# A graph attention layer: one round per group on TensorE, fixed slots, counts loaded ten at a time, rescaling on VectorE

### What is the reference?

```python
h_src, h_dst = nfeats[src], nfeats[dst]
e = leaky_relu(concat([h_src, h_dst, efeats]) @ W_attn + b_attn)[:, 0]   # one score per edge
m = concat([h_src, efeats], -1) @ W_ne                                   # one message per edge
ex = exp(e - segment_max(e, dst)[dst])
alpha = ex / segment_sum(ex, dst)[dst]
z = segment_sum(alpha[:, None] * m, dst)
out = relu(concat([nfeats, z], -1) @ W_out)
return layernorm(x + out)
```

### What was edited?

TensorE turns both halves of a tile's weights and multiplies them in the same round, from a slot known when the program is built, into one bank of `psG`; ScalarE copies both halves out in one instruction. VectorE takes over the rescaling of `acc` and adds with three operations on both blocks at once: a product of the sums with the two `half` columns, an addition, a multiplication by `alpha`. The lag goes from three windows to two, and a slot is freed by TensorE after its own tile. Each engine loads the counts of ten tiles at once, and the copies of registers into registers are gone. One exponential (`psE`), `wa_v` and the shares lie in PSUM. SyncE stores the scores of tile t-7 in the step in which it loads the edge rows of tile t (t-5 before), and VectorE's wait for the scores' store before it makes the next scores is gone.

```diff
-LAG = 3
-BEHIND = 2
+LAG = 2
+LEAD = 3
...
-        alpha = sb("alpha", [P, LAG + 1, 2])
+        alpha = sb("alpha", [P, 2])
+        picked = sb("picked", [P, 2, 3])
...
+        psE = ps("psE", [P, ST])
         psS = ps("psS", [P, ST])
         psT = ps("psT", [P, 2, 512])
-        psG = ps("psG", [P, 2, 512])
-        psR = ps("psR", [P, 512])
+        psG = ps("psG", [P, 512])
         psM = ps("psM", [P, 512])
-        wa_v = wa[:, :].rearrange("p (k f) -> p k f", f=F)[:, 0:3:2, :]
-        xT_y = psM[:, 0:P]
-        y_out = psM[:, P:2 * P]
+        wa_v = psM[:, 0:2 * F].rearrange("p (k f) -> p k f", f=F)
...
-                t, n, r = RING * k + s, RING * k + (s - RING + LAG + 2), (s + LAG) % 2
+                t, n, r = RING * k + s, RING * k + (s - RING + LEAD), (s + LEAD) % 2
...
-                sp.wait_ge(v_free[s], k + (1 if s >= RING - BEHIND else 0))
+                sp.wait_ge(v_free[s], k)
                 load_ef(t, s)
...
-            def weights_out(G, i):
-                act.wait_ge(tr[i], G)
-                act.wait_ge((agg_half, agg_done)[i], G)
-                nc.scalar.copy(pT[:, i, :], psT[:, i, :]).then_inc(pt[i], 1)
-            def rescale(G):
-                bb = act.snap(block_of[LAG], min_val=0, max_val=NB - 1)
-                sl = act.snap(slots[LAG], min_val=0, max_val=LAG)
-                act.wait_ge(lowf_in, 16)
-                act.wait_ge(merged, G)
-                for i in range(2):
-                    row = accv[:, bass.ds(bb + i, 1), :].rearrange("p a f -> p (a f)")
-                    last = nc.scalar.mul(row, row, alpha[:, bass.ds(sl, 1), i])
-                last.then_inc(scaled, 1)
-            def pass_on():
-                act.reg_mov(spare, act.snap(slots[LAG]))
-                for i in range(LAG, 0, -1):
-                    act.reg_mov(block_of[i], act.snap(block_of[i - 1]))
-                    act.reg_mov(slots[i], act.snap(slots[i - 1]))
-                act.reg_mov(slots[0], act.snap(spare))
-                act.reg_add(g, g, 1)
+            def weights_out():
+                act.wait_ge(tr[1], g)
+                nc.scalar.copy(pT[:, :, :], psT[:, :, :]).then_inc(pt[1], 1)
             def supertile(k, s, ahead):
                 t = RING * k + s
-                act.reg_mov(low_block, act.snap(coming[0]))
-                act.reg_mov(count, act.snap(coming[1]))
-                first = act.snap(low_block, min_val=0, max_val=NB - 1)
-                windows = act.snap(count, min_val=1, max_val=NB)
+                windows = act.snap(coming[s], min_val=1, max_val=NB)
                 if ahead:
                     act.wait_ge(d_in[s % 2], 16 * (RING // 2 * k + s // 2) + 16)
                 else:
                     act.wait_ge(d_in[s % 2], 16 * (t // 2) + 32)
                 with act.Fori(0, windows) as w:
-                    G = act.snap(g)
-                    act.reg_mov(block_of[0], first + w)
                     act.wait_ge(lowf_in, 16)
                     nc.scalar.activation(nbias[:, :], nidbias[:, bass.ds(t, 1)], ACT.Identity, bias=wshift[:, bass.ds(w, 1)]).then_inc(nbias_done, 1)
-                    act.wait_ge(nbias_done, G)
+                    act.wait_ge(nbias_done, g)
                     nc.scalar.activation(psS[:, :], dbc[:, s % 2, :], ACT.Square, bias=nbias[:, 0:1], scale=FAR).then_inc(sq_done, 1)
-                    weights_out(G, 1)
-                    rescale(G)
-                    act.wait_ge(nn_done, G)
+                    weights_out()
+                    act.wait_ge(nn_done, g)
                     nc.scalar.activation(ebias[:, :], wnode[:, :], ACT.Identity, bias=nn[:, 0:1], scale=-1.0).then_inc(ebias_done, 1)
-                    act.wait_ge(lowf_in, 16)
-                    act.wait_ge(ebias_done, G)
-                    nc.scalar.activation(alpha[:, bass.ds(act.snap(slots[0], min_val=0, max_val=LAG), 1), :].rearrange("p a k -> p (a k)"),
-                                         half[:, bass.ds(t, 1), :].rearrange("p a k -> p (a k)"), ACT.Exp, scale=ebias[:, 2:3])
-                    nc.scalar.activation(zs[:, :], um[:, :], ACT.Exp, bias=ebias[:, 1:2], scale=SLOPE)
+                    act.wait_ge(ebias_done, g)
+                    nc.scalar.activation(alpha[:, :], half[:, bass.ds(t, 1), :].rearrange("p a k -> p (a k)"), ACT.Exp, scale=ebias[:, 2:3])
+                    nc.scalar.activation(psE[:, :], um[:, :], ACT.Exp, bias=ebias[:, 1:2], scale=SLOPE)
                     nc.scalar.activation(zb[:, :], um[:, :], ACT.Exp, bias=ebias[:, 0:1]).then_inc(e_done, 1)
-                    weights_out(G, 0)
-                    pass_on()
-                if ahead:
-                    act.load(coming, trip[0:1, bass.ds(2 * t + 2, 2)])
+                    act.reg_add(g, g, 1)
+            def counts(k):
+                act.load(coming, trip[0:1, bass.ds(2 * RING * k, 2 * RING)].rearrange("a (t k) -> a t k", k=2)[:, :, 1])
...
-            def merge(G):
-                tb = dve.snap(tile_of[LAG], min_val=0, max_val=NT - 1)
-                bb = dve.snap(block_of[LAG], min_val=0, max_val=NB - 1)
-                bk = dve.snap(bank[0], min_val=0, max_val=1)
-                dve.wait_ge(scaled, G)
-                dve.wait_ge(agg_done, G)
-                for i in range(2):
-                    row = accv[:, bass.ds(bb + i, 1), :].rearrange("p a f -> p (a f)")
-                    last = nc.vector.scalar_tensor_tensor(row, psG[:, bass.ds(bk, 1), 0:AW].rearrange("p a f -> p (a f)"), half[:, bass.ds(tb, 1), i], row, ALU.mult, ALU.add)
-                last.then_inc(merged, 1)
-            def weigh(G):
-                dve.wait_ge(e_done, G)
-                dve.wait_ge(tr[1], G)
-                nc.vector.tensor_tensor(e1[:, :], zb[:, :], zs[:, :], ALU.max).then_inc(mx_done, 1)
+            shares = psE[:, 0:2 * AW].rearrange("p (k w) -> p k w", k=2)
+            def offsets():
+                return (dve.snap(block_of[0], min_val=0, max_val=NB - 1), dve.snap(tile_of[2], min_val=0, max_val=NT - 1),
+                        dve.snap(block_of[2], min_val=0, max_val=NB - 1), dve.snap(block_of[1], min_val=0, max_val=NB - 1))
+            def weigh():
+                dve.wait_ge(e_done, g)
+                nc.vector.tensor_tensor(e1[:, :], zb[:, :], psE[:, :], ALU.max).then_inc(mx_done, 1)
+            def share_out(tb):
+                dve.wait_ge(agg_done, g)
+                nc.vector.tensor_tensor(shares, psG[:, 0:AW].unsqueeze(1).broadcast_to((P, 2, AW)),
+                                        half[:, bass.ds(tb, 1), :].rearrange("p a k -> p (a k)").unsqueeze(2).broadcast_to((P, 2, AW)), ALU.mult).then_inc(merged, 1)
+            def merge(bb):
+                dve.wait_ge(merged, g)
+                nc.vector.tensor_tensor(accv[:, bass.ds(bb, 2), :], accv[:, bass.ds(bb, 2), :], shares, ALU.add).then_inc(added, 1)
+            def rescale(bb):
+                dve.wait_ge(added, g)
+                nc.vector.tensor_tensor(accv[:, bass.ds(bb, 2), :], accv[:, bass.ds(bb, 2), :], alpha[:, :].unsqueeze(2).broadcast_to((P, 2, AW)), ALU.mult)
             def pass_on():
                 for i in range(LAG, 0, -1):
-                    dve.reg_mov(tile_of[i], dve.snap(tile_of[i - 1]))
-                    dve.reg_mov(block_of[i], dve.snap(block_of[i - 1]))
-                dve.reg_mov(spare, dve.snap(bank[0]))
-                dve.reg_mov(bank[0], dve.snap(bank[1]))
-                dve.reg_mov(bank[1], dve.snap(spare))
+                    dve.reg_mov(tile_of[i], tile_of[i - 1])
+                    dve.reg_mov(block_of[i], block_of[i - 1])
+                dve.reg_add(block_of[0], block_of[0], 1)
                 dve.reg_add(g, g, 1)
-            def supertile(k, s, left):
+            def supertile(k, s, left, y_steps=None):
                 t = RING * k + s
                 s2, k2 = (s + 2) % RING, k + (s + 2) // RING
                 r = s % 2
-                dve.reg_mov(low_block, dve.snap(coming[0]))
-                dve.reg_mov(count, dve.snap(coming[1]))
-                first = dve.snap(low_block, min_val=0, max_val=NB - 1)
-                windows = dve.snap(count, min_val=1, max_val=NB)
+                dve.reg_mov(block_of[0], coming_block[s])
                 dve.reg_mov(tile_of[0], t)
-                scored = 16 * (RING // 2 * k + s // 2) + 16
-                with dve.Fori(0, windows) as w:
-                    G = dve.snap(g)
-                    dve.reg_mov(bn, first + w)
-                    b = dve.snap(bn, min_val=0, max_val=NB - 1)
-                    dve.reg_mov(block_of[0], b)
+                dve.reg_mov(scored, 16 * (RING // 2 * k + s // 2) + 16)
+                with dve.Fori(0, coming_count[s]):
+                    b, tb, bb, bb1 = offsets()
                     ts = bass.ds(t, 1)
-                    dve.wait_ge(node_set, G)
+                    weigh()
+                    dve.wait_ge(node_set, g)
+                    nc.vector.tensor_tensor(picked[:, :, :], node[:, bass.ds(b, 2), :],
```

(226 more changed lines are left out.)

18 lines of the change are left out of this document (5 added, 13 removed).

### What does the profiler show before the change?

How to read it: one execution, slowest core, us unless ns; L and a number is a source line. 1 busy time by engine, 2 the same in 40 slices (tenths; PEclk the granted TensorE clock), 3 DMA queues, 4 the chain that set the end, 5 groups by cost and what they waited for, 6 DMA issues and landing times.

```text
span 4930.7 us, 65300 instructions
## 1 busy us (share of the span) xinstructions
PE 2114.4 (43%) x10260; PEld 1955.9 (40%) x10261; DVE 2651.0 (54%) x5260; ACT 2266.8 (46%) x4123; POOL 3298.5 (67%) x3149
## 2 busy tenths in 40 slices
PE   0444444444444444444444444444444444444446
PEld 0444444443343334433343333333433343334436
DVE  5555555555555555555555555555555555555557
ACT  0455454444444444444444444444444444444544
POOL 6566666666766666666666767776766666666651
PEclk8666666666666666666665666666666666666666
DMA  4444444444444444444444444444444444444441
GB/s 113 122 128 129 129 129 129 129 133 130 126 139 129 131 130 134 132 121 126 131 138 128 129 129 137 131 129 129 134 127 131 135 129 131 127 129 138 131 119 52
DMA packets 409572, 628.94 MB, mean 128 GB/s; under 512 B 208412, under 2 KB 208796, under 8 KB 409332
## 3 DMA queue, kind: packets, MB, share of 16 engines
q1 hardware_dynamic: 296164, 519.51, 32.6%
q0 software_dynamic: 100096, 102.60, 11.7%
q10 hardware_dynamic: 13072, 4.80, 0.5%
HBM read 621.58 MB, written 4.81 MB: 127 GB/s over the span
## 4 chain that ended last, share of the span: by engine, by line
issue 29%; DVE 20%; another core or an unknown queue 18%; DVEq 15%; ACT 12%; ACTq 5%; PE 1%; POOL 0%
DVE u L636 5%; DVE e L705 4%; DVE prod L631 4%; DVEq L760 3%; ACT psS L506 2%; ACT pT L468 2%; DVEq L727 2%; ACT acc L478 2%; ACTq L520 2%; DVEq L698 2%; DVE acc L698 2%; ACT zs L515 1%; ACT zb L516 1%; DVEq L745 1%
## 5 line engine op out<-in xcount | busy, mean ns | idle before, releaser
L373 POOL DMA_INDIRECT V<-in_x_dram,srcs x3128 | 3273.2, 1046 | 1503.1 <-issue 907.3
L866 PE MATMUL psT<-ident,e 128*128 128x128 f32 x3136 | 831.1, 416 | 2757.7 <-DVE e L705 1561.1
L866 PEld LDWEIGHTS psT<-ident,e 128*128 128x128 f32 x3136 | 598.8, 217 | 2912.2 <-DVE e L705 1635.3
L872 PE MATMUL psG<-V,pT 128*128 x6288 | 1370.7, 390 | 0.0
L872 PEld LDWEIGHTS psG<-V,pT 128*128 128x128 f32 x6288 | 1316.9, 307 | 0.0
L468 ACT COPY pT<-psT 128x512 f32<-128x512 f32 x785 | 451.4, 575 | 1414.1 <-remote 1375.1
L631 DVE TENSOR_TENSOR prod<-V,wa 128x512 f32<-128x512 f32 x782 | 506.6, 689 | 589.3 <-issue 589.2
L705 DVE TENSOR_TENSOR e<-zb,zs 128x1024 f32<-128x1024 f32 x392 | 478.7, 1221 | 270.4 <-remote 197.2
L746 DVE CUSTOM_DVE_ANT_0 um<-ubc,psS 128x1024 f32<-128x1024 f32 x391 | 477.4, 1221 | 172.2 <-ACT psS L506 86.8
L636 DVE TENSOR_REDUCE u<-prod 128x8 f32<-128x1024 f32 x391 | 477.0, 1220 | 42.8 <-issue 8.0
L737 DVE TENSOR_SCALAR wnode<-node,half 128x3 f32 x391 | 92.5, 237 | 673.5 <-issue 457.1
(11 more groups left out here) (97 smaller groups left out, 618.6 us busy)
## 6 DMA issues: line engine op xcount, KB each, us to landing
ubc<-scores SPq DMA_DIRECT2D x391, 512.0 KB
dbc<-in_dst_dram SPq DMA_DIRECT2D x390, 512.0 KB
V<-in_edge_attr_dram SPq DMA_DIRECT2D x390, 256.0 KB
V<-in_x_dram,srcs POOLq DMA_INDIRECT x3128
scores<-u SPq DMA_DIRECT2D x391, 4.0 KB
srcs<-in_src_dram SPq DMA_DIRECT2D x390, 4.0 KB
out_dram<-y SPq DMA_DIRECT2D x12, 256.0 KB
xt<-in_x_dram ACTq DMA_DIRECT2D x6, 448.0 KB
```

What stands on the lines that cost most here:

```text
L373: nc.gpsimd.indirect_dma_start(Vx[0:n, s, j, 0:F], None, x[:, :], bass.IndirectOffsetOnAxis(ap=srcs[0:n, s, j:j + 1], axis=0)).then_inc(h_ ...
L866: last = nc.tensor.transpose(psT[:, i, j * P:(j + 1) * P], e1[:, :].rearrange("q (p j) -> q j p", j=J)[:, 4 * i + j, :], ident[:, :])
L872: last = nc.tensor.matmul(psG[:, bass.ds(bk, 1), 0:AW].rearrange("p a f -> p (a f)"), pT[:, i, j * P:(j + 1) * P], V[:, bass.ds(sv + XW * ...
```

### How long did it take before?

| | before |
|---|---|
| time, median of 3 | 4939.87 us |
| the profiled execution: time, span | 4932.51 us, 4930.7 us |
| granted TensorE clock, mean | 0.651 |
| TensorE matmuls, busy | 2114.4 us (43%) |
| VectorE, busy | 2651.0 us (54%) |
| ScalarE, busy | 2266.8 us (46%) |
| GpSimd, busy | 3298.5 us (67%) |
| DMA | 628.94 MB, mean 128 GB/s |
| chain that ended last | issue 29%, VectorE 20%, another core or an unknown queue 18%, VectorE's sequencer 15%, ScalarE 12% |

### What was expected?

The loop of VectorE, ScalarE and TensorE sets the pace, with the gathers as floor. 12.6 - 1.0 - 0.9 - 0.6 + 0.5 = 10.6 us a tile, taken as 11.6, gives 4560 us, range 4300 to 4880 us.

### What happened to the run time?

Slower: a run takes 5.3% more time than it did.

The changed kernel takes 5206.72 us (median of 9 runs, 5179.07 to 5230.99) against 4940.89 us: a ratio of 1.0527, with a 95% interval of 1.0499 to 1.0554. It is slower by 5.3%, where 4560 us were forecast.

A forecast was written before the change was run, and what follows sets the result against it.

The forecast's parts named there:

- the gathers as a floor beside the loop: GpSimd's gathers and their issue, about 10.7 us a tile, become the floor if the other engines' loop runs freely: some 4300 us.
- Register loads and moves, 1.0 us a tile: VectorE ahead of the products, idle 1.4 us a tile: loads by tens and missing moves gain 1.0 us a tile.
- The wait ahead of the additions, 0.9 us: VectorE ahead of its additions to acc: 0.9 us a tile idle, nearly all gone with the rescaling on VectorE.
- ScalarE's idle time as its program running late, 0.6 us back: ScalarE ahead of its copies, idle 3.9 us a tile: shorter code and one copy give back some 0.6 us.
- VectorE's three operations, 0.5 us more: VectorE's additions: two of 349 ns become three operations on twice the width, about 0.5 us more a tile.
- The way to slower, at 5150 us with a chance of 0.12: Copy ahead of ScalarE's bias: eight turns at low clock delay both exponentials over 0.5 us a tile; about 5150 us, slower 0.12.

### Why was the prediction wrong?

**The main cause.** While GpSimd's eight indirect gathers of a tile run, TensorE's results are held: the signals that tell the other engines of a finished turn or product come up to 14 us after the recorded end, most of them after the eighth gather. With the eight gathers of a tile as plain transfers of the same rows' size the changed kernel took 3517.3 us, with one gather of eight 3515.99 us, and with all eight 5206.72 us. The kernel before has this hold too; the change put it on the path, since turn, copy and product of a tile now stand in one row, with that copy ahead of ScalarE's exponentials, and the product frees the slot. A product that falls into the gathers is mostly done only when they are (127 of the 157 late products in the trace), only then is a slot free, and only then do the next gathers start. GpSimd's wait for a slot rose from 1.4 to 2.95 us a tile, by more than the 0.8 us that the gathers themselves got shorter. With the round split over two windows again and all else kept, the kernel took 4824.36 us, a ratio of 0.9802 to the kernel before: the one row of work is what turned a gain of about 2% into a loss of 5.3%. No run took its two parts, the place of the copy and the slot freed by the product, one without the other, so how much each costs is not shown.

**The step that failed: the gathers as a floor beside the loop.** The prediction took the gathers (10.7 us a tile) and the loop of the other engines for two separate limits and let the time come down towards the larger. The sum had no term for the one holding up the other. They are coupled through TensorE's held results: GpSimd's time for a tile is its gathers plus its wait for a slot that TensorE frees, 9.95 + 2.95 = 12.9 us in the steady part after, 10.7 + 1.4 = 12.1 us before. The gathers themselves got shorter, which no run here explains, and VectorE's savings came true in part, yet the wait grew by more than the gathers shrank.

**Register loads and moves, 1.0 us a tile: right, but off the path.** VectorE's idle time ahead of the products fell from 408.4 us over 289 tiles to 87.4 over 271, by 1.1 us a tile. With one gather of eight in both kernels it is on the path: this idle time goes from 1.1 to 0.3 us a tile, and the changed kernel takes 3515.99 us against 3807.61 us for the kernel before.

**The wait ahead of the additions, 0.9 us: wrong.** It did not go but took another form. VectorE now waits for the sums, 618.1 us over 393, 1.6 us each. With one gather of eight this wait is 0.0: it is the held product. In the kernel before, too, most of the 0.9 us was the hold: with one gather of eight it idles there for 72.7 us over 235 tiles, 0.3 us each.

**ScalarE's idle time as its program running late, 0.6 us back: wrong.** This is the misread wait behind the failed step: the prediction took 3.9 us a tile ahead of ScalarE's copies for slow code, and it is TensorE's held turns. Fewer instructions were loaded, 233 packets on the queue that brings them before and 15 after. Yet ScalarE's idle time ahead of its copies rose, from 1160.4 us over 288 tiles (first line, the kernel before) to 2022.3 over 272 (from 1000 to 4500 us; busy us, mean ns | idle before, releasers):

```profile
L468 ACT COPY pT<-psT 128x512 f32<-128x512 f32 x577 | 332.1, 575 | 1160.4 <-remote 1133.9 <-issue 23.4 <-PE psG L872 2.9
...
L456 ACT COPY pT<-psT 128x1024 f32<-128x1024 f32 x272 | 275.3, 1012 | 2022.3 <-remote 1040.7 <-PE psT L830 771.8 <-issue 209.8
```

The profile calls its end remote because the turn that it waits for is recorded as finished up to 14 us before its signal comes. With one gather of eight the changed kernel waits 662.2 us over 258 tiles there, 2.6 us each, and none of it is remote.

**VectorE's three operations, 0.5 us more: right.** They take 437 + 426 + 430 ns against two of 349, 0.6 us a tile.

**The way to slower, at 5150 us with a chance of 0.12: the right place, the wrong reason.** It said that the copy ahead of ScalarE's bias, the small operation that both exponentials need, might hold them up by over 0.5 us a tile, since eight turns are long at the low clock. The copy does hold the bias, for 3.3 us a tile on average (from the end of `nn`, VectorE's minimum, to the bias; 0.57 before). But with one gather of eight the same eight turns at a granted clock of 0.674 hold nothing: the bias waits for `nn` alone. So the length of the turns was not the reason, and that 5150 us lies close to the measured 5206.72 us is luck.

### What carries over to other kernels?

A long idle time that ends "remote", behind a TensorE instruction that is recorded as done, was TensorE's own lateness here: set its signals' times beside the other queues' work before calling it a program that runs late. Where indirect gathers on GpSimd run most of the time, keep TensorE's results at least one window ahead of their use (4824.36 us with the round over two windows, 5206.72 us in one), and let no gather wait for a product that the gathers before it hold up. What coincides with a stall is only a suspect: the broadcasts moved with every late turn, and an eighth of their bytes changed nothing.

### What did the runs show of the hardware?

Indirect gathers on GpSimd (945 ns each for 128 rows of 256 bytes, eight a tile) hold the completion of TensorE's work, turns and products alike: in the changed kernel its signals came up to 14 us late, and of 281 that were over 2 us late 194 came after the eighth gather had ended, 146 of them 11 to 13 us after a tile's first gather began. None of the 2491 signals of VectorE and ScalarE that the trace has in the same stretch was late. One indirect gather a tile holds nothing, and eight plain transfers of the same number of packets from the same queue (535 ns each) hold nothing; from how many gathers in a row the hold begins, no run shows. The Trainium skill, in SBUF — State Buffer, section "Who interferes with whom", says that a DMA never contends with a compute engine; the plain transfers and the broadcasts here agree (3517.3 us, and 5217.45 us with an eighth of the broadcasts' bytes). With eight indirect gathers TensorE was held (5206.72 us), and the measurement decides; whether it was held at SBUF no run shows. What in an indirect gather does it, the reading of the indices, the work of GpSimd or the scattered reads, stays open: no run took these apart.

The length of a matmul in the profile says little about when its result is there while such gathers run: a product recorded at 3.81 us gave its sums after 7 us here.
